# Quarter 0 of a fused attention and mixture-of-experts kernel: other places for weight splits, attention steps and router transposes

## What was changed

In quarter 0 the first eight splits move from positions 5, 6, 7, 8, 9, 10, 12, 13 to 5, 6, 8, 9, 11, 12, 13, 14; the other 24 stay. At positions 28 to 31 of part 0 of quarter 0, two attention steps are run in place of one, on TensorE, ScalarE and VectorE alike. In all quarters the router's transposes on TensorE run at step 11 (before: 12) and their copies on VectorE at step 12 (before: 13).

```diff
+DOUBLED = ((0, 28), (0, 29), (0, 30), (0, 31))
...
                 def router(k):
                     if k == 1 and q == 0:
                         logits(0, "F")
-                    if k == 12:
+                    if k == 11:
                         t.wait_ge(S["dve"], C.at("dve", (q, "wq", 3)))
...
                             for k in router_steps(q, i):
                                 router(k)
                         next(work, None)
+                        if (part, i) in DOUBLED:
+                            next(work, None)
...
-                    if k == 13:
+                    if k == 12:
                         for n in range(2):
                             v.wait_ge(S["mm"], C.at("mm", (q, "w4", n)))
                             v.tensor_copy(w4[:, half(n)], P[bank_of[q, "w4", n]][0:4, :]).then_inc(
...
                 for k in range(32):
-                    at = k + 5 if k < 6 else 2 * k - k % 2
+                    at = (5, 6, 8, 9, 11, 12, 13, 14)[k] if k < 8 else 2 * k - k % 2
                     staged_at[at // 32, at % 32] = (k,)
```

## The program it belongs to

```python
h = _layernorm(x, axis=-1) * (1 + ca) + sa
x = x + ga * _L0_attn_ref(h, ...)      # q, k, v; banded scores without softmax; layer norm
h = _layernorm(x, axis=-1) * (1 + cb) + sb
...
logits = jnp.einsum('bsh,he->bse', x, router_w) + router_b + load_balancer
rw, sel = jax.lax.top_k(logits, K)
rw = jax.nn.softmax(rw, axis=-1)
e0 = jax.nn.silu(x @ sw_w1) * (x @ sw_w3) @ sw_w2
eq = x @ me_eq_w + me_eq_b
sym = (eq @ me_wv + me_bv) @ me_wo + me_bo
e1 = jax.nn.gelu(sym @ me_c1w + me_c1b, approximate=False) @ me_c2w + me_c2b
...
e2 = h2 @ ce_gen_w + ce_gen_b
e3 = jax.nn.gelu(x @ ml_w1 + ml_b1, approximate=False) @ ml_w2 + ml_b2
return (rw[..., None] * gathered).sum(axis=2)
```

## Where the time went without the edit

| What | Value |
|---|---|
| time, median of 3 runs | 3896.98 us (3896.41 to 4539.45) |
| the profiled execution's own time | 3926.85 us |
| span of its slowest core (core 5) | 3925.3 us |
| spans of all cores | 3872.8 to 3925.3 us |
| median of cores 0 to 3, granted clock | 3880.5 us, 0.990 |
| median of cores 4 to 7, granted clock | 3918.0 us, 0.979 |
| TensorE busy | 3817.0 us (97%) |
| VectorE busy | 1822.5 us (46%) |
| ScalarE busy | 1465.1 us (37%) |
| chain of work that ended last | TensorE 91%, DMA 4%, VectorE 2% |

### One profiled run, no edit

How to read it: one execution, slowest core, us unless ns; L and a number is a source line. 1 busy time by engine, 2 the same in 40 slices (tenths; PEclk the granted TensorE clock), 3 DMA queues, 4 the chain that set the end, 5 groups by cost and what they waited for, 6 DMA issues and landing times.

```text
span 3925.3 us, 56368 instructions; the slowest of 8 cores (3872.8 to 3925.3 us)
## 1 busy us (share of the span) xinstructions
PE 3817.0 (97%) x18614; PEld 1740.9 (44%) x18614; DVE 1822.5 (46%) x3354; ACT 1465.1 (37%) x2417; POOL 317.7 (8%) x605
## 2 busy tenths in 40 slices
PE   6989899999999999999999999999999999999999
PEld 3434344444444444444444444444444444444444
DVE  1654445365446445464326446454426344434263
ACT  2344423234442244435341243535341242253412
POOL 1100000000000000000000000000000000000000
PEclk8989999999999999999999999999999999999999
DMA  9876766636675735445443645445443663453334
GB/s 183 162 175 136 226 153 189 163 116 161 156 168 122 228 128 144 153 116 137 112 113 103 173 171 135 144 123 139 109 112 84 174 182 111 118 137 104 105 81 121
DMA packets 134519, 556.06 MB, mean 142 GB/s; under 512 B 13145, under 2 KB 19677, under 8 KB 131934
## 3 DMA queue, kind: packets, MB, share of 16 engines
q0 software_dynamic: 86544, 399.03, 43.2%
q1 hardware_dynamic: 44864, 144.19, 9.9%
q10 hardware_dynamic: 2830, 9.23, 0.8%
HBM read 613.75 MB, written 112.72 MB: 185 GB/s over the span
## 4 chain that ended last, share of the span: by engine, by line
PE 91%; DMA 4%; DVE 2%; issue 2%; ACT 1%; another core or an unknown queue 0%; SPq 0%; ACTq 0%; DVEq 0%; POOL 0%; POOLq 0%
PE p L839 37%; PE p L785 28%; PE p L438 14%; PE p L928 6%; PE p L579 3%; PE p L449 1%; PE p L525 1%; DMA stmp<-wmod 1%; DMA xz<-x_fm 1%; DMA w_split<-modx 1%; PE p L448 1%; DMA x_sc<-xz 0%; PE p L558 0%; DMA ml_split<-wring 0%; DMA wring<-ml 0%
## 5 line engine op out<-in xcount | busy, mean ns | idle before, releaser
L785 PE MATMUL p<-u,wring 128*128 128x512 bf16 x5120 | 1126.2, 381 | 0.0
L839 PE MATMUL p<-hbuf,wring 128*128 128x512 bf16 x3328 | 839.7, 386 | 6.3 <-DVE wring L1712 3.6
L785 PEld LDWEIGHTS p<-u,wring 128*128 128x128 bf16 x5120 | 502.3, 98 | 608.5 <-issue 21.5
L1160 ACT ACTIVATE p<-p 128x512 f32<-128x512 f32 x240 | 139.8, 582 | 995.2 <-DVE gtmp L1667 418.3
L839 PEld LDWEIGHTS p<-hbuf,wring 128*128 128x128 bf16 x3328 | 327.2, 99 | 410.0 <-issue 69.7
L839 PE MATMUL p<-modx,wring 128*128 128x512 bf16 x1664 | 437.3, 386 | 12.0 <-ACT p L1160 11.6
L1771 DVE TENSOR_TENSOR sT<-p,sT 128x512 f32<-128x512 f32 x144 | 99.6, 692 | 430.4 <-PE p L839 415.2
L1644 DVE SCALAR_TENSOR_TENSOR acc<-gtmp,dcols,acc 128x512 f32<-128x512 f32 x384 | 283.5, 743 | 0.0
L1664 DVE TENSOR_TENSOR gtmp<-p,grow 128x512 f32<-128x512 f32 x192 | 132.8, 692 | 307.8 <-PE p L785 307.0
L839 PEld LDWEIGHTS p<-modx,wring 128*128 128x128 bf16 x1664 | 163.1, 99 | 222.1 <-issue 53.3
L438 PE MATMUL p<-hbuf,wring 128*128 128x512 bf16 x1024 | 234.7, 387 | 10.9 <-DVE u L1968 7.1
(11 more groups left out here) (242 smaller groups left out, 4093.0 us busy)
## 6 DMA issues: line engine op xcount, KB each, us to landing
wring<-w_split POOLq DMA_DIRECT2D x96, 896.0 KB, 6.0
wring<-w POOLq DMA_DIRECT2D x96, 512.0 KB, 7.3
wring<-ml_split POOLq DMA_DIRECT2D x48, 896.0 KB, 5.7
wring<-ml POOLq DMA_DIRECT2D x80, 512.0 KB, 8.3
wring<-m_split POOLq DMA_DIRECT2D x36, 896.0 KB, 5.5
wring<-m_sc POOLq DMA_DIRECT2D x44, 512.0 KB, 5.3
wring<-f_split POOLq DMA_DIRECT2D x24, 896.0 KB, 5.6
wring<-c POOLq DMA_DIRECT2D x40, 512.0 KB, 7.0
```

What stands on the lines that cost most here:

```text
L785: m = t.matmul(p[:], w[:, k, :], u[:, k, half(n)], start=k == 0, stop=k == 15)
L839: m = t.matmul(p[:], w[:, k * 128:(k + 1) * 128], moving[:, k, :], start=start and k == 0, stop=k == 3, skip_group_check=True)
L1160: s.activation(out, P[bank_of[key + (bank,)]][:], AF.Copy).then_inc(S["act"], sig(key + (name,)))
```

## Timing with the edit

The edit saved 0.67% of the run time.

The changed kernel takes 3871.6 us, the kernel before 3896.4 us (medians of five executions each): 24.8 us less. The ratio is 0.9933 with a 95% interval of 0.9919 to 0.9947, which is 26 us, with 21 to 32 us as the interval. The profiled execution took 3868.5 us.

The account below looks back on a forecast made before the run. TensorE, busy for 97% of the span, was taken as the bound. Savings of 5.8 + 6.7 + 3.1 = 15.6 us, less 1.6 us for small waits, left 14 us: 3883 us, range 3872 to 3897 us.

Parts of the forecast that it names:

- The sum: TensorE's idle time saved: 5.8 us from splits, 6.7 us from the attention drain, 3.1 us from earlier router transposes; 15.6 us.
- a danger: Attention half 3 needs its value weights 14 us sooner; with 4 us of stalls in doubled steps, about 3901 us.
- The splits would save 5.8 us: Quarter 0: moving splits apart removes TensorE's 8.75 us of waits, of which some 3 us come back.
- 8.75 us of TensorE's waits: Quarter 0: 1.73 and 4.68 us for VectorE's gated product u, 2.34 us for the router's logits.
- The store cycle: Quarter 0: split k waits for store k-2; splits 2 and 4 started 11.8 us apart, splits 4 and 6 get 7 us.
- With the drain of the last attention steps its wait of 6.7 us goes: End of quarter 0's first expert: doubled steps bring work four positions forward, ending TensorE's 6.7 us wait for ScalarE.
- The router's transposes one step earlier save 3.1 us over two quarters: Earlier transposes free attention's bank one position sooner, saving 3.1 us over two quarters.
- Small waits inside the doubled steps cost 1.6 us: Doubled steps: scores, squares and statistics follow each other more closely, costing 1.6 us, an estimate without a row.
- The value weights might come no sooner, up to 14 us of waiting: Attention half 3: load already 5.7 us late in two waits, needed four positions sooner; wait could grow by 14 us.

## Afterwards

### Why the prediction was right in its direction and wrong in its size

The prediction was 14 us faster, 3883 us, with a range from 3872 to 3897; measured was 24.8 us faster, 3871.6 us, just below that range. The main cause of the outcome is the doubling of the four attention steps in quarter 0: alone it shortens the stretch with part 1 of the first expert by 6.2 us and the stretch behind that expert (up to quarter 1's logits) by 9.8 us, and it costs 2.3 us at the doubled steps themselves. The spacing of the weight splits alone gives 9.3 us, the router's move alone 3.2 us. Stretches are means over the cores, read from TensorE's timeline.

**The sum had three waits, and a fourth was missed: this step failed.** The sum had nothing for part 1 of quarter 0's first expert, and counted the doubling there only as a danger. In the kernel before, the store of split 16 stood in SyncE's queue behind an x load and a store that wait for attention half 2, so the split two places later waited 6.9 us for its buffer, and TensorE waited 3.5 us for VectorE (mean of the cores) and then ran for a while at a lower clock. The doubling ends that half four positions sooner. With only two stores moved up in the queue, and no attention step moved, the stretch fell from 281.2 to 275.0 us, and with the doubling alone to 275.0 us too; with the doubling put in part 1, where half 2 keeps its place, it stayed long, at 282.6 us. The 6.2 us are the largest part of the prediction's error of 10.8 us.

**The splits would save 5.8 us, as 3 of the 8.75 us of TensorE's waits come back: mis-sized, and wrong in its parts.** The store cycle was taken as 11.8 us, the time between splits 2 and 4 of before, and splits 4 and 6, 7 us apart, would then be too close; that would be 4.8 us of waiting on VectorE, and the 3 us for TensorE had no row. But with the splits apart, split 6 followed split 4 after 9.1 us and waited for no store; in the changed kernel it was 8.8 us with 0.3 us of waiting. The stretch from quarter 0's first hidden product to its first output product gained 9.3 us by this part alone, where the sum had 5.8. It was not made of the waits that the sum named: with the splits apart TensorE's waits for the gated product u fell by 6.0 us and those for ScalarE's silu by 1.0 us (which the sum did not have), while the wait for the router's logits stayed, 1.5 us on average before and 2.0 us with the splits apart (the sum had 2.34 us for it). The other 2 us or so go with the granted clock of the stretch, which rose from 0.965 to 0.979. That the first stores are slower because loads share the DMA engines with them is a guess that no run isolated.

**With the drain of the last attention steps its wait of 6.7 us goes: right mechanism, too small.** The wait went as forecast, but the stretch behind the expert fell from 465.1 to about 456 us, 9 us, with the doubling at either place. The rest goes with TensorE's clock. In the kernel before, TensorE's timeline on core 2 shows the wait and what followed:

```profile
857.82 1.87 PE L839 MATMUL p<-modx,wring 128*128 128x512 bf16 x4 [6.69 <-ACT p L1160]
859.49 3.62 PE L839 MATMUL p<-hbuf,wring 128*128 128x512 bf16 x8
...
867.45 1.89 PE L839 MATMUL p<-hbuf,wring 128*128 128x512 bf16 x8
```

Eight matmuls took 3.62 us right behind the wait and 1.89 us 8 us later: half the clock, 1.2 GHz in place of 2.4. The views by windows of core 2 say the same, first 840 to 880 us of before, then 830 to 870 us of after; the number behind the last engine is the granted clock:

```profile
840.00:880.00 40.00, 32.19 (x137) 13.68 (x136) 25.41 (x56) 20.90 (x33) 1.61 (x4) 0.91 0.42 157
```

```profile
830.00:870.00 40.00, 39.84 (x184) 17.94 (x185) 26.04 (x63) 27.67 (x46) 3.18 (x6) 1.00 0.66 234
```

The Trainium skill, page "TensorE: Matmul & The Clock Gate", section "HAM oscillation — how this bites in real kernels", says that idle gaps put the engine back to its lower clock; the trace agrees, with a granted clock of 0.91 where the wait is and 1.00 where it isn't. So this wait was worth its idle time and 2.3 us on top, and the prediction counted idle time only.

**The router's transposes one step earlier save 3.1 us over two quarters: right.** The move alone took 3.2 us, 1.6 in each of quarters 1 and 2, and nothing elsewhere.

**Small waits inside the doubled steps cost 1.6 us: right in kind, a little small.** At the doubled steps the cost was 2.3 us, and with splits and doubling together the stretch up to the first output product is 2.8 us longer than with the splits alone. The mechanism was chiefly another than the one named: two table loads of ScalarE, 1.28 us each, come ahead of the last silu, behind which TensorE waits 1.5 us; the squares cost only 0.4 us. This is read from the timelines; no run isolates the loads.

**The value weights might come no sooner, up to 14 us of waiting: it didn't happen.** The two waits for them were 3.6 us together before and 3.2 us after (means of the 8 cores), though the second is needed four positions earlier.

The terms as measured: 9.3 + 6.2 + 9.0 + 3.2 - 2.8 = 24.9 us, against 24.8 us by the whole kernel's medians. That they meet within 0.1 us is luck: the ratio's interval is 21 to 32 us, and the means of the stretches ahead of quarter 1 carry about 1 us of chance each.

### What to carry to other kernels

When work is moved forward in one engine's program, list what every in-order queue holds behind the waits that the moved work ends, the DMA queue of SyncE too: a store that is ready can stand behind an unrelated wait, and what it holds is a buffer that another engine wants. Price an idle stretch of TensorE of several us as its idle time plus the slower matmuls behind it, read from the same timeline. And where effects are a few tenths of a per cent, compare stretches between fixed instructions on every core, and count each core from the same instruction: here the stretches repeated within a few tenths of a us from quarter 1 on, while the whole time spread by several us.

### What the runs showed of the hardware

- A table load of ScalarE took 1.28 us, and the next activation started 1.29 us after it: no further cost in the timeline. With two loads and two activations, 4.0 us together, ahead of the last silu TensorE waited 1.5 us.
- The same wait was followed by full clock on some cores and by a lower one on others. Ahead of the first output product TensorE waited 1.48 us in the changed kernel, and 1.48 to 1.69 us with the doubling alone; the 16 matmuls behind it took 3.61 us on all cores of the former and 5.30 us on two of the 8 cores of the latter (core 3 of each):

```profile
561.86 3.61 PE L788 MATMUL p<-u,wring 128*128 128x512 bf16 x16 [1.48 <-ACT stmp L1269]
```

```profile
558.77 5.30 PE L788 MATMUL p<-u,wring 128*128 128x512 bf16 x16 [1.48 <-ACT stmp L1269]
```

- A wait of 4.68 us was followed by 8 matmuls in 3.21 us, and one of 6.69 us by 4 in 1.87 us and then 8 in 3.62 us; at full clock 8 took 1.89 us.
- From quarter 1 on the kernel repeats very closely: the stretch from quarter 1's logits to quarter 2's was 881.5 us on all 8 cores of four runs with different starts, while the stretch from quarter 0's first hidden product to its first output product varied by up to 8 us between cores of one run.
